# Two blocks of the last expert step sorted as one group, with a new slot table

**Trace summary.** How to read it: one execution, slowest core, us unless ns; L and a number is a source line. 1 busy time by engine, 2 the same in 40 slices (tenths; PEclk the granted TensorE clock), 3 DMA queues, 4 the chain that set the end, 5 groups by cost and what they waited for, 6 DMA issues and landing times.

```text
span 650.3 us, 15419 instructions
## 1 busy us (share of the span) xinstructions
PE 575.7 (89%) x4528; PEld 529.5 (81%) x4528; DVE 432.7 (67%) x1628; ACT 236.9 (36%) x466; POOL 277.6 (43%) x327
## 2 busy tenths in 40 slices
PE   1289989999999997889999999999999999998960
PEld 1179877989899897788999987988878889998960
DVE  4676583776778578656767749769869879562321
ACT  1024435352544433333333352352342343332320
POOL 2452736045270725563727172066074174270413
PEclk9999999999999998989999999999999999998995
DMA  8577979565766656688979776666765756877731
GB/s 289 181 234 229 283 212 287 153 194 179 212 192 178 184 182 192 187 258 262 294 222 282 222 241 161 195 164 175 202 178 167 195 176 175 246 204 240 234 88 44
DMA packets 114404, 133.16 MB, mean 205 GB/s; under 512 B 10931, under 2 KB 77491, under 8 KB 114070
## 3 DMA queue, kind: packets, MB, share of 16 engines
q1 hardware_dynamic: 106134, 115.39, 60.3%
q0 software_dynamic: 8192, 16.79, 8.4%
HBM read 103.05 MB, written 29.10 MB: 203 GB/s over the span
## 4 chain that ended last, share of the span: by engine, by line
PE 65%; DVE 15%; issue 7%; DMA 6%; POOL 4%; ACT 1%; POOLq 0%; SPq 0%; DVEq 0%; ACTq 0%
PE up_gate L907 18%; PE up_gate L900 14%; PE y L861 12%; PE side L915 3%; PE y L863 3%; POOL y_rows L456 2%; PE side L981 2%; PE side L931 2%; DMA y_dram<-y_tile 2%; DMA rows<-rows_dram 2%; DVE hidden L591 2%; POOL rows_dram L440 2%; DVE x_res L641 2%; DVE attn_xT L803 1%; PE side L997 1%
## 5 line engine op out<-in xcount | busy, mean ns | idle before, releaser
L456 POOL DMA_INDIRECT y_rows<-y_dram,rows_of x128 | 129.5, 1012 | 237.1 <-DMA y_dram<-y_tile 202.1
L591 DVE TENSOR_TENSOR hidden<-up_gate,hidden 128x256 f32<-128x256 f32 (+1 forms) x240 | 116.5, 488 | 115.2 <-ACT hidden L501 56.8
L501 ACT ACTIVATE hidden<-up_gate 128x256 f32<-128x256 f32 (+1 forms) x240 | 104.9, 437 | 234.5 <-PE up_gate L907 118.8
L907 PE MATMUL up_gate<-rows_T,up 128*128 128x128 f32 x1440 | 183.7, 277 | 0.6 <-ACT hidden L501 0.4
L907 PEld LDWEIGHTS up_gate<-rows_T,up 128*128 128x128 f32 x1440 | 172.9, 193 | 8.2 <-issue 6.1
L440 POOL DMA_INDIRECT rows_dram<-rms_out,rows_of x128 | 127.1, 993 | 118.8 <-DVE rows_of L729 82.1
L900 PE MATMUL up_gate<-rows_T,up 128*128 128x128 f32 x960 | 134.0, 284 | 4.9 <-issue 3.3
L900 PEld LDWEIGHTS up_gate<-rows_T,up 128*128 128x128 f32 x960 | 121.7, 197 | 13.6 <-issue 10.9
L861 PE MATMUL y<-down,hidden 128*128 x480 | 74.8, 279 | 1.2 <-DVE hidden L591 1.2
L861 PE MATMUL y<-down_a,hidden 128*128 x480 | 73.2, 275 | 0.0
L861 PEld LDWEIGHTS y<-down,hidden 128*128 128x128 f32 x480 | 64.5, 195 | 1.9 <-issue 1.9
(11 more groups left out here) (159 smaller groups left out, 604.2 us busy)
## 6 DMA issues: line engine op xcount, KB each, us to landing
up<-in_up SPq DMA_DIRECT2D x120, 352.0 KB, 3.5
up<-in_up SPq DMA_DIRECT2D x120, 256.0 KB, 3.2
rows<-rows_dram SPq DMA_DIRECT2D x48, 256.0 KB, 3.2
y_dram<-y_tile SPq DMA_DIRECT2D x48, 256.0 KB, 2.8
rows_dram<-zeros SPq DMA_DIRECT2D x12, 256.0 KB, 4.6
rows<-rows_dram SPq DMA_DIRECT2D x16, 192.0 KB, 4.4
y_dram<-y_tile SPq DMA_DIRECT2D x16, 192.0 KB
rows_dram<-rms_out,rows_of POOLq DMA_INDIRECT x128
```

Of the source, the lines that this page charges most:

```text
L456: pool.indirect_dma_start(out=gath[b % 2][:, (TB * k2 + c) * P:(TB * k2 + c + 1) * P], out_offset=None, in_=y_d[g], in_offset=bass.Indirec ...
L501: act.activation(hid[n % 4][:, 0:w], src, ACT.Silu).then_inc(silu_done, 1)
L591: dve.tensor_tensor(h, u, h, ALU.mult).then_inc(mult_done, 1)
L907: last = pe.matmul(U[q % 3][:, c * P:(c + 1) * P], upW[n % RING][:, at + c * P:at + (c + 1) * P], rows_, start=True, stop=True)
```

**Starting point.**

| what | before |
|---|---|
| median of 3 runs | 652.49 us (652.05 to 652.85) |
| the profiled execution's own time | 652.04 us |
| its span | 650.3 us |
| busy: TensorE / VectorE / ScalarE / GpSimd | 575.7 / 432.7 / 236.9 / 277.6 us |
| TensorE busy in 480 to 520 us | 39.23 of 40 us |
| TensorE busy in 560 to 600 us | 36.52 of 40 us |
| granted TensorE clock, 560 to 580 / 580 to 600 / 600 to 620 us | 1.00 / 0.91 / 1.00 |
| mean of one indirect gather (L456) / scatter (L440) on GpSimd | 1012 / 993 ns |
| VectorE busy in 400:440, 440:480, 480:520, 520:560 us | 30.57, 32.59, 35.92, 30.89 us |

**Task.**

```python
x = x + 0.5 * _L0_ffn_ref(_layernorm(x), ...)    # step 0, experts of layer 0
x = x + _L0_attn_ref(_layernorm(x), ...)         # gated attention
x = x + 0.5 * _L0_ffn_ref(_layernorm(x), ...)    # step 1
x = x + 0.5 * _L1_ffn_ref(_layernorm(x), ...)    # step 2, experts of layer 1
x = x + _L1_attn_ref(_layernorm(x), ...)         # linear attention (cumulative sums)
x = x + 0.5 * _L1_ffn_ref(_layernorm(x), ...)    # step 3

# an expert step: 8 experts, the best 2 of each token
xn = rms_norm(x, norm_scale)
scores = xn @ w_router.T                  # top 2 -> ids, weights
u, gate = split(xn @ w_up[id].T)          # 2 x 256 in layer 0, 2 x 352 in layer 1
out = sum over the 2 of weight * ((u * silu(gate)) @ w_down[id].T)  + skip
```

**Patch.** In step 3, blocks 1 and 2 form one group, number 4: they are ranked together, scattered by 16 indirect DMAs into a buffer of their own, and padded once. Its tiles are (2048 + 1016) // 128 = 23 in place of 15 + 15, so there are 233 slots in place of 240. The order of step 3 is block 0 (15 tiles), the group (23), block 3 (15). The group has to be scattered before its first tile, so block 2 gets shorter tables of its own (`WAY[3][2] = 1`): its last scatters come 21 to 28 slots after the end of its step 2, and the group begins 30 slots after it, where block 2 began 45 slots after it before. All other slots are new too, and rows are loaded one slot sooner (`LOAD_ROWS`). The DRAM buffer of the group is filled with zeros at the start, six more stores.

```diff
-GROUPS = [[0], [1], [2], [3]]
-STEP = [[0, 1, 2, 3], [0, 1, 2, 3], [0, 1, 2, 3], [0, 1, 2, 3]]
+GROUPS = [[0], [1], [2], [3], [1, 2]]
+STEP = [[0, 1, 2, 3], [0, 1, 2, 3], [0, 1, 2, 3], [0, 4, 3]]
...
-LOAD_ROWS = 2
-LEAD = 37
-LAG = (4, 13, 6, 13, 5)
+LOAD_ROWS = 3
+LEAD = 36
+LAG = (3, 27, 14, 11, 10)
 
 COMBINE = (((7, 9),),
-           ((10, 10),),
-           ((6, 8),),
-           ((6, 9),))
-ATTENTION = (({3: 9, 4: 10, 5: 15, 6: 15, 7: 17, 8: 18, 9: 19, 10: 20, 11: 20, 12: 24, 13: 25, 14: 25, 15: 26},),
+           ((8, 13),),
+           ((7, 8), (7, 8),),
+           ((6, 8),))
+ATTENTION = (({3: 10, 4: 10, 5: 11, 6: 12, 7: 15, 8: 16, 9: 19, 10: 20, 11: 22, 12: 23, 13: 24, 14: 24, 15: 26},),
              None,
-             ({3: 9, 4: 11, 5: 14, 6: 14, 7: 16, 8: 17, 9: 17, 10: 17, 11: 18, 12: 18, 13: 20, 14: 20, 15: 21, 16: 21, 17: 22, 18: 25, 19: 25, 20: 27, 21: 28},),
+             ({3: 8, 4: 8, 5: 9, 6: 9, 7: 11, 8: 11, 9: 11, 10: 11, 11: 12, 12: 12, 13: 13, 14: 13, 15: 14, 16: 14, 17: 15, 18: 15, 19: 15, 20: 17, 21: 18},
+              {3: 8, 4: 8, 5: 8, 6: 8, 7: 10, 8: 10, 9: 10, 10: 10, 11: 10, 12: 10, 13: 10, 14: 11, 15: 11, 16: 11, 17: 12, 18: 12, 19: 12, 20: 14, 21: 15},),
              None)
-ROUTE = (({"stats": 7, "guess": 10, "root": 11, "norm": 12, "skip": 20, "z": 14, "score": 15, "first": 15, "second": 16, "rank": 18, "assign": 18, "weights": 20, "scatter": 19},),
-         ({"stats": 26, "guess": 27, "root": 28, "norm": 29, "skip": 31, "z": 31, "score": 33, "first": 34, "second": 34, "rank": 35, "assign": 35, "weights": 37, "scatter": 37},),
-         ({"stats": 13, "guess": 17, "root": 17, "norm": 18, "skip": 20, "z": 20, "score": 22, "first": 22, "second": 26, "rank": 27, "assign": 27, "weights": 35, "scatter": 29},),
-         ({"stats": 30, "guess": 30, "root": 31, "norm": 31, "skip": 40, "z": 33, "score": 33, "first": 33, "second": 33, "rank": 35, "assign": 35, "weights": 42, "scatter": 39},))
-WAY = ((0, 0, 0, 0), (0, 0, 0, 0), (0, 0, 0, 0), (0, 0, 0, 0), (0, 0, 0, 0))
+ROUTE = (({"stats": 6, "guess": 6, "root": 6, "norm": 8, "skip": 10, "z": 10, "score": 11, "first": 11, "second": 13, "rank": 15, "assign": 15, "weights": 20, "scatter": 17},),
+         ({"stats": 28, "guess": 29, "root": 29, "norm": 31, "skip": 32, "z": 33, "score": 34, "first": 34, "second": 34, "rank": 35, "assign": 35, "weights": 39, "scatter": 39},),
+         ({"stats": 17, "guess": 19, "root": 20, "norm": 20, "skip": 21, "z": 23, "score": 24, "first": 25, "second": 25, "rank": 27, "assign": 27, "weights": 31, "scatter": 29},),
+         ({"stats": 18, "guess": 19, "root": 20, "norm": 21, "skip": 28, "z": 23, "score": 24, "first": 24, "second": 24, "rank": 26, "assign": 26, "weights": 31, "scatter": 28},
+          {"stats": 15, "guess": 15, "root": 15, "norm": 15, "skip": 21, "z": 16, "score": 16, "first": 16, "second": 17, "rank": 18, "assign": 18, "weights": 26, "scatter": 21},))
+WAY = ((0, 0, 0, 0), (0, 0, 0, 0), (0, 0, 0, 0), (0, 0, 1, 0), (0, 0, 0, 0))
```

**Effect.** Run time went up by 1.0%.

The changed kernel took 659.15 us (median of 10 runs, 652.25 to 661.71), the kernel before 651.93 us beside it (10 runs, 649.05 to 652.85). The ratio is 1.0105, with a 95% interval of 1.0069 to 1.014: slower by about 7 us, with seven tiles less. The runs of the changed kernel also scatter more than those of before.

The account below looks back on a forecast made before the run. TensorE was taken to set the pace: 652.5 - 14.8 (seven tiles) - 2.7 (block 3's wait) + 11 (group's stall) = 646.0 us, perhaps a microsecond less from the new slots; predicted 645.5 us, range 638 to 653.

Parts of the forecast that it names:

- The seven tiles: In step 3, seven tiles less on TensorE's path at 2.12 us each: 14.8 us saved.
- The wait of 2.7 us for block 3's first rows: TensorE's 2.7 us stand before block 3's tiles in step 3 goes, as its scatters precede the group's gathers.
- The stall of 11 us on the group's first rows: At the group's first tile, GpSimd's round trip of 40.9 us against 30 us of TensorE work: about 11 us lost.
- TensorE's work in these slots is some 12 x 2.12 plus about 4.5: In the 13 slots before the group's first tile, tiles plus block 3's attention give TensorE 30 us of work.
- the new slots elsewhere may give a microsecond back: The new slots away from the group's first rows cost nothing and may save a microsecond.
- The rival that was named: Block 2's attention and routing, squeezed into 30 slots, overload VectorE: some 10 us more, 656 us; chance of slower 0.10.

**Why the prediction was wrong.**

**The main cause.** The tables that place linear attention and routing between steps 2 and 3 cost 22 us. The seven tiles gave 14. With all the new slots, but blocks 1 and 2 sorted apart and 240 tiles, the kernel took 673.8 us (1.0346 of the kernel before); with only these late tables put back it took 651.7 us (1.0016). The change asks for tables of this kind: the group begins 30 slots after block 2's step 2 ends, where block 2 alone had 45, block 3's tiles begin 38 slots after its own and not 45, and block 1 has to be out of the attention's work buffers, which all blocks share, before block 2 needs them. Whether the tables had to be as tight as they are, for block 0 above all, no run tried.

**The seven tiles, right.** They were forecast at 2.12 us each, 14.8 us. With the group run at 30 tiles the kernel took 672.5 us (1.0319 of the kernel before) and with 23 tiles 659.2 us (1.0105), which is 13 to 14 us, and four tiles in the last stretch took 8.48 us before and after.

**The wait of 2.7 us for block 3's first rows, right.** It went, as its scatters now come ahead of the group's gathers.

**The stall of 11 us on the group's first rows, wrong in size.** The way from the last eviction of step 2 through eight gathers and sixteen scatters was put at 40.9 us (its terms, 2.8 + 24 x 1.28 + 7.3, add up to 40.8) and measured 41.1. That it came so close is in part luck: GpSimd stood 2.88 us between gathers and scatters for the group's row numbers, which the sum did not have, and the last scatter landed in 2.25 us and not in 4.44. What failed was the other side, "TensorE's work in these slots is some 12 x 2.12 plus about 4.5", 30 us, taken as the time that the slots last. The work was about that (33.76 us busy at a mean granted clock of 0.91, some 31 us of full clock), but the slots took 38.9 us, since TensorE stood 5.1 us in them, 3.65 of these for block 2's normalised rows, and ran on at a granted clock of 0.69 from 500 to 510 us. So the stand for the group's rows was 2.2 us. And sorting apart or together made no difference, with the same slots and 30 tiles: 673.8 against 672.5 us.

**The step that failed outright: "the new slots elsewhere may give a microsecond back."** The prediction summed TensorE's work, tile by tile, and priced the one wait that GpSimd's queue was sure to bring. It took the dense stretches to run at TensorE's pace. From 360 to 600 us TensorE was idle for 19.2 us in place of 8.7, and its granted clock was 0.95 in place of 0.99, by an estimate up to 0.04 x 240 = 10 us of full clock. The two make some 20 us; take the 14 off and most of the loss of 7 us is there.

**How the slots cost it.** A finished block has to be stored, gathered by GpSimd (eight issues, 1.3 us each), combined and normalised by VectorE before TensorE can transpose it for the attention. Before, VectorE reached the attention's square root at slot 11 and TensorE its transposes at slot 16. In the new table that is slot 8 and slot 11, right behind the combining. VectorE runs its program in order: at 363 us it had waited 4.0 us for the last gather, and another block's scores stood behind the new block's statistics, holding a bank that TensorE wanted for its next rows. TensorE stood 3.4 us and ran on at half clock (twelve matmuls in 2.79 us in place of 1.34). With half of the gathers behind step 2 left out, VectorE's waits for them fell from 5.0 to 0.8 us, and the changed kernel from 659.2 to 649.7 us, while the kernel before took 652.7 with the same cut (1.004 of its own time). So some 9 us of what the new tables cost hang on the way through the gathers. The rest is not traced to one place: behind 337 us TensorE still waited 15.7 us, all but 2.3 of them for results of VectorE and ScalarE. Moving the scores ahead of the wait took the stand at 367 us away and won nothing (661.3 us), and neither did the old slots up to the third routing (659.2 us): the waits turned up at other results.

**The rival that was named was nearly right.** The prediction gave it 656 us and a tenth of the chances: block 2's attention and routing squeezed, each slot waiting for VectorE. The time was 659.2. But VectorE was not overloaded, as it was put there: from 360 to 600 us it was busy for 165.6 us in place of 178.2. It was late, not full. And block 2's own table was the small part: with the blocks sorted apart and block 2 on the table that the other blocks use the kernel took 670.7 us in place of 673.8, with overlapping intervals.

**The clock.** It fell where TensorE had stood: behind 3.44 us of standing at 367 us the granted clock was 0.50 for the next 2.8 us, and the stretch from 500 to 510 us, behind 3.65 us, shows 0.69. The Trainium skill, page "TensorE: Matmul & The Clock Gate", section "HAM oscillation — how this bites in real kernels", tells of the same pattern: waits between bursts of matmuls bring the clock down, and the next burst starts slow. This trace agrees at these two places, and over the run the clock was 0.959 of full for 0.978. Idle matmuls in six of the waits raised it to 0.971 and the kernel took 661.4 us, so the clock by itself was not shown to be a cost that can be had back.

**What to carry to other kernels.**

Work taken off the busiest engine counts only if what the removal asks of the order costs less: here 14 us of tiles were bought with tables that moved attention and routing closer to the results they read, for 22 us. In a schedule of fixed slots on engines that run in order, measure the distance from each result to its reader in the time that the producer's chain takes (store, gathers, landing, combine), and not only in slots or in busy shares; a slot shrinks when its side work is moved elsewhere (2.0 us without side work in the changed kernel, 4.7 us with a piece of the attention's sums). And test the price of a tighter schedule by itself, without the change that it serves: one run told more than all the sums.

**What the runs showed of the hardware.**

- The clock fell behind 2.71 us of standing in the kernel before (1.00 over 560 to 580 us, 0.91 over 580 to 600 us), behind 1.67 us and 0.72 us more at 467 to 469 us in the changed kernel (0.83 over 460 to 480 us), and behind 0.97 and 0.78 us at 500 to 502 us in the run with idle matmuls (0.66 over 500 to 510 us). It stayed at 1.00 behind 1.85 and 0.69 us at 421 to 422 us in the changed kernel. So in these runs the length of a stand alone does not tell whether the clock falls.
- With half the gathers left out of step 2, the clock stayed at 1.00 over 360 to 380 and over 460 to 480 us; both stretches show 0.83 in the changed kernel. It fell to 0.83 over 480 to 500 us, behind 3.67 us of standing for block 2's normalised rows.
- A fully busy TensorE can hide a halved one: from 368.4 to 371.2 us in the changed kernel it counts as busy for all 2.80 us at a granted clock of 0.50. From 460 to 480 us it counts as busy for 17.49 of 20 us with 97 matmuls, some of them wider, where ten clean microseconds of the last step (610 to 620 us) hold 92.
